# Graph network in one kernel: POOL adds the branch sums, a second attention with one exp, a narrower last strip

## The edit

It has five parts, which come together.

1. In `branch_sums` there are four masks. A head takes 26 slots in turn: 25 tiles and one in which its sums lie (`room`), both branches in float32 and their total. ACT's tile 3 of a head takes the slot of the head before's sums, so it waits until those are stored.
2. DVE only reduces; POOL weighs and adds (`add_up`), after its fourth part of the next head's `v` and ahead of the fifth. `V_PARTS` has five parts of five tiles.
3. The table and the sums lie in DRAM by head, so that a head is one contiguous piece of 1700 bytes a partition; where all heads of a strip are moved at once (`gat_linear`, `gat_nodes`) the pieces are 340 bytes.
4. The second attention's sums are the new `scaled_sums`, whatever the spread: weights scaled by a target's own factor, which the division takes out again. A source then has the larger of a constant, `near`, and one exp. `target_shares` prepares the row for it with three more operations. `gat_sums` and its rows run only for a wide spread, after it.
5. `aggregate_strip` streams only the live columns of the last strip.

The source shares move into `g.att`, and the fill of masks past the live columns goes; PE's last block of a tile takes 54 columns of the mask.

```diff
-MASKS = 3
+MASKS = 4
...
-V_PARTS = ((0, 7), (7, 13), (13, 19), (19, 25))
+V_PARTS = tuple((lo, lo + PERIOD) for lo in range(0, TILES, PERIOD))
...
+    live = min(SW, N_NODES - i * SW)
...
-                for lo, hi in halves(SW):
+                for lo, hi in halves(live):
...
+                                               op0=ALU.mult, op1=ALU.subtract)
+                if g.n == 2:
+                    link(ins)
+                    link(dve.tensor_scalar(g.att[:, 1, :], g.att[:, 1, :], k.top[:, 0:1], 0.0, ALU.add, ALU.max))
+                    dve.tensor_scalar(g.att[:, 1, :], g.att[:, 1, :], SLOPE - 1.0, None, ALU.mult)
...
+def scaled_sums(nc, k, g):
...
+        def each_step(eng, fn, j, between=None):
+            for s in range(SLOTS):
+                fn(j * TILES + s, s, s)
+            if between:
+                between()
+            with eng.Fori(0, TILES // SLOTS - 1) as u:
+                for slot in range(SLOTS):
+                    fn(u * SLOTS + (j * TILES + SLOTS + slot), u * SLOTS + (SLOTS + slot), slot)
...
+            def _(sp):
+                def load_row(i):
+                    sp.dma_start(row[:, i * SW:(i + 1) * SW], g.scale_row[0, i * SW:(i + 1) * SW]
+                                 .partition_broadcast(P)).then_inc(row_in[i], 16)
+                def load_tab(i):
+                    at = slice(i * STRIP, (i + 1) * STRIP)
+                    sp.dma_start(tab[:, at, :], g.table[0, :, at, :]).then_inc(tab_in[i], 16)
+                load_row(0)
+                for i in range(STRIPS):
+                    load_tab(i)
+                for i in range(1, STRIPS):
+                    load_row(i)
+                for j in range(STRIPS):
+                    sp.wait_ge(acc_out, j + 1)
+                    sp.dma_start(g.sums[0, :, j * STRIP:(j + 1) * STRIP, :], sums[:, j % 2]).then_inc(stored[j % 2], 16)
+                for x in (0, 1):
+                    sp.wait_ge(stored[x], 16 * len(range(x, STRIPS, 2)))
+
...
+                nc.scalar.activation(near[:, :], g.att[:, 0, :], ACT.Exp, bias=k.top[:, 2:3]).then_inc(near_ready, 1)
+                act.wait_ge(far_ready, 1)
+                for j in range(STRIPS):
+                    act.wait_ge(row_in[j], 16)
+
+                    def step(n, s, slot):
+                        act.wait_ge(steps_done, n + 1)
+                        act.nop(nofuse=True)
+                        nc.scalar.activation(e[:, slot, :], row[:, j * SW:(j + 1) * SW], ACT.Exp,
+                                             bias=far[:, bass.ds(s, 1)]).then_inc(exps, 1)
+                    each_step(act, step, j)
...
+                    dve.wait_ge(steps_done, SLOTS + (j + 1) * TILES)
...
+                    for c in range(0, STRIP, per_bank):
...
+                        ins = dve.tensor_copy(sums[:, j % 2, c:c1, :], acc[:, j % 2, at:at + (c1 - c) * w1]
+                                              .rearrange("p (t c) -> p t c", c=w1))
+                    ins.then_inc(acc_out, 1)
...
+                for j in range(STRIPS):
+                    def step(n, s, slot):
+                        dve.wait_ge(exps, n + 1)
+                        dve.nop(nofuse=True)
+                        dve.scalar_tensor_tensor(
+                            out=e[:, slot, :], in0=e[:, slot, :], scalar=near[:, bass.ds(s, 1)],
+                            in1=one(k.C[:, :, j * SW:(j + 1) * SW], s),
+                            op0=ALU.max, op1=ALU.mult).then_inc(weights, 1)
+                    each_step(dve, step, j, (lambda: finish(j - 1)) if j else None)
+                finish(STRIPS - 1)
...
+                for j in range(STRIPS):
+                    if j > 1:
+                        pe.wait_ge(acc_out, j - 1)
...
+                        pe.wait_ge(weights, n + 1)
+                        for c in range(STRIP):
+                            ins = pe.matmul(acc_tile(j, c), e[:, slot, c * P:(c + 1) * P], one(tab, s),
+                                            start=isinstance(s, int) and s == 0 and c % per_bank == 0, stop=False,
+                                            skip_group_check=True)
+                        ins.then_inc(steps_done, 1)
+                    each_step(pe, step, j)
...
-        mask = m.sb("mask", [P, MASKS, NP], BF16)
+        mask = m.sb("mask", [P, MASKS, LIVE], BF16)
-        src_part = m.sb("src_part", [P, 2, TILES * heads], F32)
-        sums = m.sb("sums", [P, TILES, 2, w1], F32)
+        low = m.sb("low", [P, TILES // PERIOD, heads], F32)
...
 
+        UNITS = TILES + 1
+        assert 2 * UNITS % MASKS == 0
+
         def slot(e, s):
-            return (e * TILES + s) % MASKS
-
-        def freed(e, h, s):
-
-            at = e * TILES + s
-            before = [(n, n % MASKS) for n in range(-2 * TILES, 0)]
-            before = [(n, slot((n + 2 * TILES) // TILES, (n + 2 * TILES) % TILES)) for n, _ in before]
-            before += [(n, n % MASKS) for n in range(at)]
-            back = at - max(n for n, of in before if of == at % MASKS)
-            return h * TILES + (s - back + 1 + TILES)
+
+            return (e * UNITS + s) % MASKS
+
+        def freed(h, s):
+
+
+            before = s - MASKS if s >= MASKS else s - MASKS + 1
+            return h * TILES + (before + 1 + TILES)
+
+        def room(e, n):
+
+            flat_room = mask[:, slot(e, TILES), :].bitcast(F32)
+            if n == 0:
+                return flat_room[:, 0:TILES * 2 * w1].rearrange("p (t x c) -> p t x c", x=2, c=w1)
+            return flat_room[:, TILES * 2 * w1:TILES * 3 * w1].rearrange("p (t c) -> p t c", c=w1)
 
         def block_of(e, t):
...
-                        store(h - 1)
-                    store(heads - 1)
+                        store(1 - e, h - 1)
...
+                    next_head(1, 1)
+                    with sp.Fori(1, heads // 2) as u:
+                        for e in (0, 1):
+                            next_head(e, u * 2 + e)
+                    store(1, heads - 1)
...
+                    def add_up(e, h):
+                        pool.wait_ge(reduced, h * len(groups) + 3 * len(groups))
+                        pool.nop(nofuse=True)
+                        both, total = room(e, 0), room(e, 1)
+                        shares = g.att[:, 2:4, :].rearrange("p x (t h) -> p t x h", h=heads)
+                        pool.tensor_tensor(both, both, shares[:, :, :, bass.ds(h, 1)].broadcast_to([P, TILES, 2, w1]),
+                                           ALU.mult).then_inc(shared, 1)
+                        pool.wait_ge(shared, h + 1)
+                        pool.nop(nofuse=True)
+                        pool.tensor_tensor(total, both[:, :, 0, :], both[:, :, 1, :], ALU.add).then_inc(added, 1)
+
+                    def head(e, h, sums_before):
                         link = Chain(pool, v_chain, h * (len(V_PARTS) * 6))
                         pool.wait_ge(tab_in, h * 16 + 16)
-                        for lo, hi in V_PARTS:
+                        for n, (lo, hi) in enumerate(V_PARTS):
+                            if sums_before and n == len(V_PARTS) - 1:
+                                add_up(1 - e, h - 1)
...
+                    head(0, 0, False)
+                    head(1, 1, True)
+                    with pool.Fori(1, heads // 2) as u:
+                        for e in (0, 1):
+                            head(e, u * 2 + e, True)
+                    add_up(1, heads - 1)
...
-                            act.wait_ge(tiles_done, freed(e, h, s))
+                            if s == MASKS - 1:
+                                act.wait_ge(stored, h * 16 + 16)
+                            else:
+                                act.wait_ge(tiles_done, freed(h, s))
...
-                        dve.wait_ge(stored, h * 16 + 16)
+                        both = room(e, 0)
...
-                        dve.wait_ge(reduced, h * len(groups) + 3 * len(groups))
-                        dve.nop(nofuse=True)
-                        shares = g.att[:, 2:4, :].rearrange("p x (t h) -> p t x h", h=heads)
-                        dve.tensor_tensor(sums[:, :, :, :], sums[:, :, :, :],
-                                          shares[:, :, :, bass.ds(h, 1)].broadcast_to([P, TILES, 2, w1]),
-                                          ALU.mult).then_inc(shared, 1)
-                        dve.wait_ge(shared, h + 2)
-                        dve.tensor_tensor(sums[:, :, 0, :], sums[:, :, 0, :], sums[:, :, 1, :],
-                                          ALU.add).then_inc(added, 1)
...
+                            if s == 0:
+                                pe.matmul(block_of(e, LAST)[:, 0:half], k.zeros[:, 0:P],
+                                          v[:, 0, 0, :, :].rearrange("p r c -> p (r c)"), start=False, stop=False,
+                                          skip_group_check=True)
...
-                                    ins = pe.matmul(block_of(e, t), mask[:, slot(e, s), t * P:(t + 1) * P],
```

(12 more changed lines are left out.)

130 lines of the change are left out of this document (89 added, 41 removed).

## The computation

```python
def gat_conv(x, src, dst, W, att_src, att_dst, bias, heads, out_c, concat):
    xh = (x @ W).reshape(N, heads, out_c)
    a_src = jnp.sum(xh * att_src, axis=-1)
    a_dst = jnp.sum(xh * att_dst, axis=-1)
    alpha = jax.nn.leaky_relu(a_src[src] + a_dst[dst], 0.2)
    e = jnp.exp(alpha - segment_max(alpha, dst)[dst])
    coef = e / segment_sum(e, dst)[dst]
    return segment_sum(xh[src] * coef[:, :, None], dst)   # + bias
...
agg = segment_sum(x[src] + edge_emb, dst)                 # each of the five layers
```

## The kernel as it stood

| what | us |
|---|---|
| median of three runs | 2518.39 |
| lowest and highest | 2512.57, 2521.12 |
| profiled execution | 2503.54 |
| its span, first to last instruction | 2501.4 |
| PE busy in it | 1876.9 |
| DVE busy | 1497.5 |
| ACT busy | 1100.2 |
| POOL busy | 851.1 |

### Its profile

One profiled execution on the slowest core, in us unless ns is written; L12 is line 12 of the kernel. 1 busy time (PEld: TensorE's weight loads), 2 busy tenths in 40 slices (PEclk: granted clock), 3 DMA queues, 4 the chain that ended last, 5 costly groups with the idle time before them and its releaser, 6 DMA issues. The chain is left out here.

```text
span 2501.4 us, 63883 instructions
## 1 busy us (share of the span) xinstructions
PE 1876.9 (75%) x24587; PEld 1492.8 (60%) x24702; DVE 1497.5 (60%) x2352; ACT 1100.2 (44%) x1774; POOL 851.1 (34%) x613
## 2 busy tenths in 40 slices
PE   4799999539999634767777771288816999999996
PEld 2698999426666434667667671277814555555554
DVE  6898999165666535888888885399971110110113
ACT  1455555105554316888888881198910110110100
POOL 0999897035554505656655600000031000000000
PEclk8899999669999867999999996599968999999998
DMA  1100000121111111123213112301020000000001
GB/s 48 37 14 13 13 14 13 28 62 39 41 42 41 32 61 37 35 36 35 34 30 30 15 31 60 106 16 27 10 80 14 9 7 6 6 8 4 13 15 41
DMA packets 134984, 75.13 MB, mean 30 GB/s; under 512 B 65226, under 2 KB 122863, under 8 KB 134512
## 3 DMA queue, kind: packets, MB, share of 16 engines
q1 hardware_dynamic: 131415, 69.13, 12.0%
q0 software_dynamic: 3328, 2.56, 0.6%
HBM read 53.01 MB, written 18.66 MB: 29 GB/s over the span
## 5 line engine op out<-in xcount | busy, mean ns | idle before, releaser
L1946 ACT ACTIVATE branch_mask<-branch_row,att_att 128x3126 bf16<-128x3126 f32 (+1 forms) x208 | 467.5, 2293 | 82.8 <-PE branch_acc L2020 48.0
L2020 PE MATMUL branch_acc<-branch_v,branch_mask 128*128 128x102 bf16 x5000 | 274.2, 213 | 122.5 <-DVE branch_mask L1978 61.7
L427 POOL DMA_INDIRECT swp_slab<-records,e_rows x100 | 331.7, 3317 | 90.3 <-POOLq L108 55.6
L1978 DVE TENSOR_TENSOR branch_mask<-branch_mask,k_C 128x3126 bf16<-128x3126 bf16 (+1 forms) x208 | 303.8, 1491 | 68.8 <-ACT branch_mask L1946 68.3
L2020 PEld LDWEIGHTS branch_acc<-branch_v,branch_mask 128*128 128x128 bf16 x5000 | 243.7, 100 | 139.0 <-DVE branch_mask L1978 73.3
L2278 DVE SCALAR_TENSOR_TENSOR sage_y<-sage_pO,k_rdeg,sage_b 128x128 f32<-128x128 f32 x125 | 34.6, 344 | 470.7 <-PE sage_pO L2203 470.4
L859 PE MATMUL sage_pA<-k_C,k_x_parts 128*128 x2175 | 304.9, 297 | 4.7 <-issue 0.8
L859 PEld LDWEIGHTS sage_pA<-k_C,k_x_parts 128*128 x2250 | 173.1, 98 | 132.1 <-issue 1.6
L2259 ACT ACTIVATE sage_aggT<-sage_pA 128x640 f32<-128x640 f32 x25 | 17.6, 703 | 496.0 <-PE sage_pO L2203 392.6
L351 PE MATMUL swp_pw<-swp_key_hot,swp_low_hot 128*128 128x100 bf16 x1568 | 199.5, 216 | 30.1 <-DVE swp_key_hot L345 30.1
L859 PE MATMUL sage_pA<-k_C,sage_parts 128*128 x1460 | 203.4, 297 | 2.2
(11 more groups left out here) (297 smaller groups left out, 3190.6 us busy)
## 6 DMA issues: line engine op xcount, KB each, us to landing
branch_row<-dst_row SPq DMA_DIRECT2D x24, 384.0 KB
mean_feat<-in_edge_attr SPq DMA_DIRECT2D x100, 72.0 KB, 1.9
branch_row<-dst_row SPq DMA_DIRECT2D x8, 411.0 KB, 6.4
sum_shares<-dst_rows SPq DMA_DIRECT2D x10, 320.0 KB, 5.6
sage_edges<-edgeT SPq DMA_DIRECT2D x25, 122.5 KB
table<-lin_tab SPq DMA_DIRECT2D x5, 340.0 KB, 2.5
branch_tab<-table SPq DMA_DIRECT2D x8, 212.5 KB
att_sums<-branch_sums SPq DMA_DIRECT2D x8, 212.5 KB
```

The lines of the kernel that those rows point to most:

```text
L427: pool.indirect_dma_start(slab[:, t % 2, j * ROW:(j + 1) * ROW, :].rearrange("p e f -> p (e f)"), None, k.records, bass.IndirectOffsetOnAx ...
L1946: nc.scalar.activation(mask[:, slot(e, s), cols(lo, hi)], row[:, cols(lo, hi)], ACT.Relu, bias=g.att[:, 1, bass.ds(h + s * heads, 1)], sca ...
L1978: dve.tensor_tensor(at[:, cols(lo, hi)], at[:, cols(lo, hi)], k.C[:, s, cols(lo, hi)], ALU.min).then_inc(masked, 1)
L2020: ins = pe.matmul(block_of(e, t), mask[:, slot(e, s), t * P:(t + 1) * P], v[:, s, 0:2, :, :].rearrange("p x r c -> p (x r c)"), start=Fals ...
```

## Timing with the edit

Faster: a run takes 3.6% less time than it did.

| | kernel before | changed kernel |
|---|---|---|
| median | 2517.7 us | 2425.0 us (2420.9 to 2431.1) |
| ratio to the kernel before, from all runs | | 0.9636, 95% interval 0.9609 to 0.9662 |
| the profiled execution | 2503.5 us | 2424.6 us |
| its span | 2501.4 us | 2422.8 us |

The forecast was 2440 with 2411 to 2472. From profile to profile it was -78 us and became -79; from median to median the change is worth 92.6 us.

What follows compares the result with a forecast made beforehand. Waits bound the branch stage (no engine full), DVE and ACT the second attention's sums, PE the last layers. Terms -51.7, -11, -15 sum to -78: 2503.5 to 2426, plus 14.9 gives 2440 us, range 2411 to 2472.

Steps and rivals of the forecast that it cites:

- The last step of the sum: Whole kernel: profiled execution forecast at 2426 us, plus the 14.9 between earlier median and profile, gives 2440.
- The forecast's own range: Whole kernel: 2425 to 2455 us around the forecast of 2440, without the rivals; chance 0.44.
- part 3: First attention's branch stage: first two heads +1, six heads -15, end -2, next phases' loads +1; -15 us.
- Part 1: Second attention's sums: PE becomes the bound at 1.155 us a step; with start and skipped phases -51.7 us.
- The bound by starts: Second attention's sums: 1.12 us a step, weight loads counted start to start, gain 55.4 us.
- Part 2: Last strip in the five last layers: second half cut from 128 to 53 columns, 30 ns x 375 matmuls, 11 us gained.
- Rival 4: Last strip: the narrower width gives nothing, by the weight load; 2451 us; chance 0.07.
- the step on the start: Branch stage's first two heads: POOL late, head 1's tile 3 waits until 1044, head 1 ends at 1100; +1 us.
- Rival 3: Branch stage: the gate costs nothing, 64 us a head, first two heads -6; total -99, 2419 us; chance 0.15.
- Rival 2: Branch stage: POOL bounds it at 70.5 us a head, stage +11, total -52, 2466 us; chance 0.18.
- Rival 5: Branch stage: POOL starves, every part takes 15.4 us, 84.5 a head; total +42, 2560 us; chance 0.03.
- signs named ahead: Trace: sums' loads gapless at 0.115 us, clock 1.0, strip 4 shorter by 2.2 us, ACT idle once a head at tile 3.

Runs made afterwards that it cites:

- late-gate run: Changed kernel with each head's total stored twice, ACT waiting for the second store; ratio 0.9738 to the kernel before.
- DVE's adding: Changed kernel with DVE, not POOL, weighing and adding the two branches' sums behind its reduces; ratio 0.9545 to the kernel before.

## Afterwards

### Why the prediction was right, and where its sizes were off

| part | forecast | profile to profile | taken back by itself |
|---|---|---|---|
| 1, second attention | -51.7 | -56.9 | -50 to -52 (trace -58) |
| 2, last strip | -11 | -9.3 | -8 to -10 (strips: 5 x 2.31 = 11.5) |
| 3, branch stage | -15 | -20.8 | -26 to -28 (trace -26 to -28) |
| the rest | 0 | +8.3 | |
| sum | -78 | -78.6 | -84 to -90 (median to median -92.6) |

The rest is the 7.8 us ahead of the first linear stage and 0.5 elsewhere. So the agreement to one microsecond between the profiles is partly luck: the parts came out 9 larger in sum and code that isn't touched took it back. The last step of the sum failed by its own working: it added the 14.9 us by which the profile of before lay under its median, as if every kernel's profile did; that of the changed kernel lies at its median. A profile is one draw, and in the stretch that isn't touched the profiles differ by 12 us. The forecast's own range held the result at its lower edge.

By terms, part 3 came out between the profiles as: first two heads with their loads +3.3 (forecast +1), six heads -25.4 (-15), the end -3.3 (-2), the first linear stage and the phases behind it +5.2 (no term), the phase behind the sums -0.5 (+1).

**Part 1** was right in its mechanism: PE became the bound, its loads run without a gap. The mis-sized term is the step, 141.5 / 125 = 1.13 us with the slow first microseconds in it, where 1.155 and 2 us for those stood; 1.155 was read from a row of two steps whose length (2.31 us) runs from the first start to the last end, and so has the whole of the last load in it (a load lasts 0.194 us in the changed kernel). The bound by starts, 1.12, was the better reading, and the sum had named it. Start (-7.3 against -7.6) and skipped phases (+6.5 against +6.9) came out as worked out from rows.

**Part 2**: 30 ns a matmul was forecast and 30.8 measured. There is luck in that: 274 less 213 is 61 and not 57, so that the prediction's own row gave 34. Rival 4 is out: the narrower matmuls took 30.8 ns off a pair, and with the full width back the strip went back to 20.54 us, as the earlier trace rows had spoken for. The Trainium skill (TensorE: Matmul & The Clock Gate, section "LDWEIGHTS (loading the stationary operand)") gives the time of a load by its columns; that a matmul could not come in under it was the prediction's own step, and the measurement decides against that.

**Part 3** was right in its shape and too small. The gate opens 22.4 us after the reduce in head 1, as the step on the start had it (1044 - 1022 = 22), and head 1 takes 78.2 us, as it had too (1100 - 1022). From head 2 on the gate opens after 8.8, the sum of its pieces with nothing in the way; the 1.2 us that I added for POOL's sharing with DVE did not come, since POOL reaches the sums as the reduces end, and its operations took 1.75 and 1.07 us. With 55.7 behind the gate where 48.9 + 7.1 = 56.0 stood, a head is 64.5 instead of 66.2: six heads, 10 us. The late-gate run shows that this is the right chain: 3.2 us at the gate are 3.2 us a head. Rival 3 had the head right (64) and the start wrong (it had POOL catch up early; head 1 waited 16.9 us). Rival 2 is out: POOL is busy for 57 of 64.5 us, but a head doesn't follow it, as DVE's adding showed (there POOL is busy for 50 to 58 us in heads 1 to 6, and heads of 50 are as long as the others). It was near all the same: its five parts at 12.6, 63 us a head, came out as 58.7, dearer beside the masks (11 to 17) and cheap beside the reduces (4.1). Rival 5 did not come, though single parts were over its 14.4; its 15.4 had been a part of seven tiles (238 elements, 34 a tile).

Two terms were missed. The prediction put 0 to 1 us on the next phases' loads in 340-byte pieces, and these show no cost (32.4 us from those loads to the second linear stage, 32.9 before). It had no term for the first linear stage's stores in such pieces, and they cost 3 to 5. The mechanism is not their own landing alone: a load of the next input stood behind such a store, and with the load ahead of it 2.4 us came back. The Trainium skill (DMA: Bandwidth & Descriptors, section "Specifications") says that pieces under 512 bytes don't run at the full rate; the trace agrees (5.5 us to landing, 2.5 in the earlier trace rows), and I had left it out of the sum. And the narrower masks put a 54-column load into every masked block of PE, 0.18 us, which is named ahead of the prediction and has no price in it; it lies beside ACT's masks, which go on without a pause, and so cost little.

Of the signs named ahead, those of a right forecast are all in the profile: loads without gaps at 0.113 us, the granted clock at 0.97 over the stage and 1.00 from 1612 us on, strip 4 shorter by 2.3, ACT held at tile 3 once a head and long in head 1. One large wait was not named: ACT waits 39.7 us for its row's loads, more than for the gate, as it had before the change too (34 us). What shorter loads would be worth was not tried.

### What to carry to other kernels

When work moves to an engine that is otherwise behind, price it by the place in that engine's queue where it will stand, above all in the first rounds, before the engine has caught up: here the two operations cost 2.8 us a head and, for one head, a wait of 16.9. A buffer that is shared for want of room turns its release into a gate; add its chain up from rows (here the sum without a margin, 8.8, was what came), and then see whether the head's length follows it one for one. And add parts up against a profile, but carry no offset of one profile over to another: look first at how much the profiles differ where nothing is changed.

### What the runs showed of the hardware that was not expected

A product with a weight load of 54 bfloat16 columns is dearer than one with 128. In a block of 25 products, one load of 54 among 24 of 128 lengthens the block by 0.18 to 0.19 us: 1.16 to 1.34 with 102 columns moving, 0.65 to 0.84 with 51. (The product's output is narrower with it, 54 partitions; no run parts the two. The load's own row hardly grows: 103 ns on average, 97 to 100 for 128 columns.) A full block has 26 ns a product (0.65 / 25). The Trainium skill (TensorE: Matmul & The Clock Gate, section "Weight-path perf modes — Fast Weight Load (FWL) and DoubleRow") says that the fast load is on when the number of weights is 128 and the type is not float32; the direction agrees with these blocks, and the size, some seven products for one short load, is the runs' own.

A skipped phase is not free: two phases that only test a flag on every engine cost 6.5 us (10.7 against 4.2) with nothing to hide them; the forecast had 6.9 from the earlier trace rows.
